# Ten maxima in each of two attention layers, with and without products of zeros behind them

**Profiler page.** The page is one execution under the profiler, slowest core; times in us unless marked ns, Lnnn a source line. Parts: engine busy times, 40 slices in busy tenths (PEclk is TensorE's granted clock), DMA queues, the critical chain, the costliest instruction groups (busy, mean ns, idle before and its releaser), DMA issues.

```text
span 1433.5 us, 24893 instructions
## 1 busy us (share of the span) xinstructions
PE 1327.5 (93%) x9572; PEld 805.5 (56%) x9572; DVE 1001.2 (70%) x1287; ACT 877.9 (61%) x1635; POOL 630.1 (44%) x1001
## 2 busy tenths in 40 slices
PE   5998999999999997589987999989999999999798
PEld 5977734444444445455655898754444444445698
DVE  6756399999999974366543554669999999982522
ACT  3436658888888863423223643418888888877442
POOL 3544436544445444511224333726655645565020
PEclk9889999999999998799998999999999999999899
DMA  7100735654656412000000002523344455531001
GB/s 273 5 1 6 259 84 113 148 112 94 118 110 127 92 25 80 31 0 1 0 1 30 1 1 104 163 90 80 94 98 98 106 113 122 113 79 41 30 21 40
DMA packets 77306, 111.15 MB, mean 78 GB/s; under 512 B 21588, under 2 KB 51030, under 8 KB 76790
## 3 DMA queue, kind: packets, MB, share of 16 engines
q0 software_dynamic: 31968, 51.42, 17.9%
q1 hardware_dynamic: 44500, 57.29, 12.4%
q10 hardware_dynamic: 720, 0.83, 0.2%
HBM read 77.09 MB, written 27.66 MB: 73 GB/s over the span
## 4 chain that ended last, share of the span: by engine, by line
PE 83%; DVE 6%; DMA 3%; ACT 3%; issue 2%; POOL 2%; SPq 0%; ACTq 0%; POOLq 0%; DVEq 0%
PE PS L987 23%; PE PS L1250 21%; PE PS L452 9%; PE PS L453 8%; PE PS L454 8%; PE PS L451 3%; PE PS L1528 2%; PE PS L1238 2%; PE PS L587 1%; PE PS L406 1%; PE PS L1570 1%; PE PS L515 1%; PE PS L1004 1%; POOL hT_r L431 1%; DMA pqk<-arena_r 1%
## 5 line engine op out<-in xcount | busy, mean ns | idle before, releaser
L1202 DVE TENSOR_REDUCE nmx<-PS 128x1 f32<-128x1024 f32 x512 | 624.2, 1224 | 40.3 <-PE PS L987 25.8
L1306 ACT ACTIVATE arena<-PS 128x512 f32<-128x512 f32 x1024 | 555.7, 595 | 120.8 <-PE PS L1238 120.8
L987 PE MATMUL PS<-arena_r 49*128 49x512 f32 x1024 | 373.2, 444 | 5.7 <-DVE nmx L1202 3.4
L1238 PE MATMUL PS<-arena_r 51*128 51x512 f32 x1024 | 374.2, 445 | 0.0
L1250 PE MATMUL PS<-arena,Vc 128*32 128x256 f32 x4096 | 342.5, 406 | 2.6
L987 PEld LDWEIGHTS PS<-arena_r 49*128 49x128 f32 x1024 | 155.1, 184 | 203.3 <-issue 188.2
L1250 PEld LDWEIGHTS PS<-arena,Vc 128*32 128x32 f32 x4096 | 114.7, 149 | 171.0 <-ACT arena L1306 142.8
L1238 PEld LDWEIGHTS PS<-arena_r 51*128 51x128 f32 x1024 | 155.2, 184 | 10.6 <-ACT arena L1306 9.1
L1120 POOL DMA_DIRECT2D arena_r<-pqk x256 | 129.6, 506 | 14.8 <-DMA pqk<-arena_r 7.7
L1122 POOL DMA_DIRECT2D arena_r<-pqk x256 | 126.8, 495 | 3.2 <-PE PS L1238 1.7
L431 POOL TENSOR_TENSOR hT_r<-hT,hT_r 128x512 fp32r<-128x512 f32 x48 | 62.4, 1305 | 124.8 <-ACT hT_r L423 123.9
(11 more groups left out here) (200 smaller groups left out, 2232.9 us busy)
## 6 DMA issues: line engine op xcount, KB each, us to landing
arena_r<-pqk POOLq DMA_DIRECT2D x256, 128.0 KB, 3.1
pqk<-arena_r SPq DMA_DIRECT2D x32, 512.0 KB, 3.7
arena_r<-pqk POOLq DMA_DIRECT2D x256, 64.0 KB, 3.1
od<-OE SPq DMA_DIRECT2D x64, 128.0 KB
Vc<-arena SPq DMA_DIRECT2D x64, 64.0 KB, 1.8
aux<-od SPq DMA_DIRECT2D x16, 256.0 KB
aux<-rd SPq DMA_DIRECT2D x16, 256.0 KB
X<-in_x SPq DMA_DIRECT2D x4, 512.0 KB, 6.5
```

Source lines behind the costliest of these rows:

```text
L987: last = nc.tensor.matmul(bank(max_bank(g) + half), QS_r[0:MAX_ROWS, s, t * P:(t + 1) * P], KS_r[0:MAX_ROWS, s, half * CW:(half + 1) * CW] ...
L1202: nc.vector.tensor_reduce(nmx[:, g // TT % 4, g % TT:g % TT + 1], bank2(max_bank(g)), AX.X, ALU.max, negate=True).then_inc(S["max_used"], 1)
L1238: nc.tensor.matmul(bank(b), KS_r[rows_, s, t * P:(t + 1) * P], QS_r[rows_, s, half * CW:(half + 1) * CW], start=True, stop=True).then_inc( ...
L1306: nc.scalar.activation(PT[:, u % 4, half * CW:(half + 1) * CW], bank(item % RING), ACT.Exp, scale=HEADS[L]["scale"]).then_inc(S["ring_used ...
```

**Starting point.**

- median of 3 executions: 1432.73 us (1431.67 to 1449.04)
- profiled execution, own time: 1435.28 us
- its span in the trace: 1433.5 us
- TensorE busy: 1327.5 us (93%)
- VectorE busy: 1001.2 us (70%)
- mean granted TensorE clock: 0.964

**Task.**

```python
energy = jnp.einsum('bhqd,bhkd->bhqk', q, k)           # l1
att = jax.nn.softmax(energy, axis=-1) / D ** 0.5
out = jnp.einsum('bhqk,bhkd->bhqd', att, v)
...
scores = jnp.einsum('bhqd,bhkd->bhqk', q, k) / np.sqrt(HD)   # l3, q and k rotated
attn = jax.nn.softmax(jnp.where(attn_mask[:, None, None, :], scores, -jnp.inf), axis=-1)
out = jnp.einsum('bhqk,bhkd->bhqd', attn, v)
```

**Change tried.** The three products of zeros behind each of the ten maxima are left out, in both head layers (60 products in all), and the helper that issued them is removed.

```diff
-        def fill(pe, b, n):
-
-            for _ in range(n):
-                nc.tensor.matmul(bank(b).rearrange("p (a t) -> p a t", t=16), ident[:, 0:P // 2].bitcast(BF16),
-                                 zeros8[:, :].bitcast(BF16)[:, None, :].to_broadcast([P, CW // 16, 16]),
-                                 start=True, stop=True)
...
             for g in range(EARLY, LEAD):
                 pe_max(pe, L, g)
-                fill(pe, 1, 3)
                 if g == TT + 1:
                     pe_turn(pe, L, 0, 0)
```

**After the run.** New time over old: 1.0062, so slower.

Without the zeros the kernel takes 1443.85 us (median of 20 executions, 1438.46 to 1454.17) against 1433.23 us (median of 20): 10.6 us more by the two medians, a quotient of 1.0074; over all executions the ratio is 1.0062, with a 95% interval of 1.0038 to 1.0085. The kernel before has slow executions of its own, which no trace shows: three of these 20 took 1449.04 to 1449.25 us, and of the 25 timed beside the experiments five took 1446.0 to 1455.87 us at a mean granted clock of 0.947 to 0.954, against 0.964 to 0.972 in the other twenty. The mean granted clock lay between 0.941 and 0.952 in all 20 executions of after; in the profiled execution of before it was 0.964.

The account below looks back on a forecast made before the run. The prediction took the lead-in to be bound by TensorE, VectorE next: 3.6 us off, against about 2.9 us for the clock, net 0.7 to 1.2 us faster. It forecast 1431.5 us, range 1427.0 to 1436.5.

Parts of the forecast that it names:

- What the zeros cost in the lead-in: Head layers' lead-ins: TensorE paces them by a little; without zeros VectorE runs maxima back to back, saving 1.9 and 1.7 us.
- VectorE hides a half clock: In the lead-in, two products at half rate still fit in VectorE's 1.19 us a maximum, so a half clock costs nothing there.
- That the clock may fall: In each head layer, TensorE's granted clock falls without the zeros, as its busy share drops; two chances in three in each.
- What the fall costs: In the first steps of scores, 3 to 6 us at half clock cost 1.5 to 3 us; about 2.9 us in sum.
- The rival side of the forecast: Clock falls in both layers, staying low for 6 us of scores each time: +6.0 - 3.6, 1435.1 us; no separate chance given.
- The sum: Over both head layers: 3.6 us off for the lead-ins, against about 2.9 us for the clock; net 0.7 to 1.2 us faster.
- the 1.2 us beside it: Whole kernel: the upper end of the forecast net gain, 0.7 to 1.2 us faster.

**Why the prediction was wrong.**

The main cause is TensorE's clock. Without the zeros it falls to 1.2 GHz in the lead-in of both head layers (the ten maxima that run ahead of the first scores) and stays there long into the scores. In the profiled execution the first 17 steps of the first layer took 35.73 us instead of 21.60 and the first 7 of the second 13.68 instead of 8.61: 19.2 us lost, against 2.9 us gained in the lead-ins. With two zeros of full size behind each maximum the clock stayed at 1.00 and the kernel took 1431.02 us; without any it took 1443.85.

- **What the zeros cost in the lead-in: right in kind.** The forecast was that TensorE paced the lead-in and that VectorE, back to back, would save 1.9 and 1.7 us. Where the clock held (two zeros) the lead-ins were 2.2 and 1.9 us shorter. In the changed kernel they were only 1.4 us shorter each, since at half clock VectorE still waits 0.17 to 0.24 us between groups of maxima: the claim that VectorE hides a half clock was nearly but not wholly true.
- **That the clock may fall: right.** The forecast gave it two chances in three in each layer. The profiled execution shows it in both layers, and the mean clock of all 20 executions (0.941 to 0.952) lies below the 0.964 of the profiled one before; a mean doesn't show where the clock fell.
- **What the fall costs: the step that failed.** The forecast priced it at 3 to 6 us of half clock in the scores, 1.5 to 3 us a layer, from two other stages where the clock had come back about 3 and 6 us after dense products of 128 rows and 128 columns began (3.6 and 6.0 by the lines below). In the scores the half clock lasted 35.7 and 13.7 us of the profiled execution and cost 14.1 and 5.1 us. Over the whole kernel, with the gain in the lead-ins taken off, the median loss was 10.6 us; 6.1 us were measured with the zeros missing in the first layer alone (1439.68 us, an interval of 0.4 to 11.6), which leaves 4.5 for the second. The forecast's 3 to 6 us did hold for the kind of products that they were read from: a burst of sixteen zeros of full size, put ahead of the scores, brought the clock back after about 4.7 and 3.7 us. The steps of scores issue other products (49 and 51 rows, and values with 32 columns), and the price was carried over to them without a row that shows it there.
- **The rival side of the forecast was right in mechanism and too small.** It named the fall in both layers with a long stay as the strongest way to slower, but capped the stay at 6 us of scores a layer, and so the time at 1435.1 us.
- **The sum.** The lead-ins' 3.6 us less 2.9 for the clock give the 0.7 us of the forecast; the 1.2 us beside it, from which the 1431.5 us come, has no working.

The lines behind the price, of the kernel before: the first product of the dense work in the one stage, at half clock until about 752.6 us, and the windows of the other, where it begins at 777.29 us and the clock came back at about 783.3:

```profile
748.99 0.76 PE L452 MATMUL PS<-aux_r,hT_r 128*128 128x512 f32 x1 [2.60 <-issue]
```

```profile
777.00:780.00 3.00, 2.71 (x6) 0.50 0.00 0
...
783.00:786.00 3.00, 3.00 (x14) 0.95 0.00 0
```

The Trainium skill, "TensorE: Matmul & The Clock Gate", section "What's actually happening", says that throttled is the default state and that activity releases the throttle, by how busy the array has been recently. The trace agrees in part: the clock held at 1.00 with zeros of full size behind each maximum, and fell to 0.50 without them. But the clock did not follow the busy time that a profile shows: between 200 and 220 us TensorE was busy 20.0 of 20 us, at 0.50 throughout.

What stays open is why the clock came back after 17 steps in one execution and after 6 in another. The steps before and after its return issue the same instructions, and no run here separates them. That the products' rows and columns are what matters fits the burst, which brought the clock back, and zeros of 32 rows and 32 columns, which did not hold it; which of the two counts, and how much of either, is not shown.

**What to carry to other kernels.**

Work that TensorE does for nobody can be holding its clock, so read the granted clock around it before taking it out, and price a fall by how long the clock stays low in the work that follows, not by how fast it recovered under other products. Keep such filler just short of the next limit: with two zeros instead of three, VectorE was back to back and the clock still held, though a gain over the whole kernel is not shown (1431.02 us, a ratio of 0.9983 with an interval of 0.9945 to 1.002). A burst just ahead of the stage that TensorE limits repairs the clock but costs about what it saves, 5.4 to 5.9 us a layer here.

**What the hardware showed that was not expected.**

- TensorE can be busy in every microsecond and remain at half clock: steps of scores took 2.17 us instead of 1.27 for up to 35.7 us. Five slow stretches stand in the traces, and the clock came back only after 17 steps in the first layer and 7 in the second (no zeros), 6 in the first (zeros in the second layer only), and 8 in the first and 16 in the second (zeros of 32 rows and 32 columns): neither layer is always the longer. Where the scores began at full clock, the same steps held 1.00.
- Zeros on 32 rows and 32 columns took as long as zeros on 128 and 128 (three in 0.82 us at full clock) but did not hold the clock: in the first layer it fell at about 181.6 us, three rounds into the lead-in, and the kernel took 1458.51 us.
